# Edge lists of a graph layer: search, ranks and places moved beside the token stage and the key bias

**Profiler page.** The page is one execution under the profiler, slowest core; times in us unless marked ns, Lnnn a source line. Parts: engine busy times, 40 slices in busy tenths (PEclk is TensorE's granted clock), DMA queues, the critical chain, the costliest instruction groups (busy, mean ns, idle before and its releaser), DMA issues. The chain is left out here.

```text
span 1628.1 us, 20749 instructions
## 1 busy us (share of the span) xinstructions
PE 1052.7 (65%) x6876; PEld 569.2 (35%) x6935; DVE 907.4 (56%) x2556; ACT 584.0 (36%) x1106; POOL 245.0 (15%) x275
## 2 busy tenths in 40 slices
PE   3926999600555760355448687738777689777896
PEld 1512555300111550233213464414554543244432
DVE  2364444399766847766264343557667545635553
ACT  0402333200999600000035333403333257534574
POOL 1012333100000057777000000000000000000000
PEclk7957999855555665555579786957778799889998
DMA  3500000100000011111000300020000000000001
GB/s 57 115 0 1 1 0 0 52 0 0 1 1 1 1 18 8 9 9 8 2 0 1 52 7 1 1 53 1 0 1 1 1 0 1 1 1 0 1 1 26
DMA packets 35529, 17.60 MB, mean 11 GB/s; under 512 B 29548, under 2 KB 34668, under 8 KB 34924
## 3 DMA queue, kind: packets, MB, share of 16 engines
q1 hardware_dynamic: 26776, 13.93, 4.1%
q0 software_dynamic: 4640, 1.48, 1.2%
q10 hardware_dynamic: 4020, 1.02, 0.4%
HBM read 14.96 MB, written 1.46 MB: 10 GB/s over the span
## 5 line engine op out<-in xcount | busy, mean ns | idle before, releaser
L2290 POOL DMA_INDIRECT es_gs<-g_table,e_psrc x144 | 146.6, 1018 | 43.8 <-issue 43.8
L2204 PE MATMUL k_pp<-k_moved,k_hot_q 128*128 128x288 f16 x168 | 66.8, 398 | 78.8 <-ACT k_moved L2229 78.1
L2433 PE MATMUL es_cp<-e_turned_hot 128*128 128x128 bf16 x272 | 67.3, 426 | 65.4 <-DVE e_turned_hot L2350 65.4
L2219 ACT ACTIVATE k_apart<-k_iota_s,k_minus_col 128x144 f16<-128x144 f16 x168 | 67.7, 404 | 96.5 <-PEq L2106 96.5
L117 PE MATMUL a_spare<-zeros 128*128 128x512 bf16 x258 | 81.0, 402 | 9.9 <-PEq L1241 6.2
L2229 ACT ACTIVATE k_moved<-k_apart,k_d,k_minus_d 128x144 f16<-128x144 f16 x168 | 83.3, 497 | 0.0
L2350 DVE TENSOR_SCALAR e_turned_hot<-es_digits 128x136 bf16<-128x136 bf16 x512 | 58.4, 205 | 33.5 <-PE es_cp L2433 33.5
L2412 ACT ACTIVATE es_vals<-es_e 128x48 f32<-128x48 f32 x12 | 2.9, 243 | 195.4 <-DVE es_e L2358 195.4
L1855 DVE SCALAR_TENSOR_TENSOR m_conv<-m_raw,m_cw,m_conv 128x504 f32<-128x504 f32 (+2 forms) x96 | 70.6, 735 | 3.4
L2433 PEld LDWEIGHTS es_cp<-e_turned_hot 128*128 128x128 bf16 x272 | 40.0, 149 | 91.2 <-DVE e_turned_hot L2350 66.0
L1407 POOL TENSOR_TENSOR a_km<-a_k,a_headrow 64x1024 f32<-64x1024 f32 x32 | 59.9, 1889 | 64.3 <-ACT a_k L1533 60.5
(11 more groups left out here) (677 smaller groups left out, 2485.1 us busy)
## 6 DMA issues: line engine op xcount, KB each, us to landing
a_tgt<-in_L_attn_edge_index SPq DMA_DIRECT2D x2, 2048.0 KB
es_gs<-g_table,e_psrc POOLq DMA_INDIRECT x144, 2.5
k_ends<-in_L_ffn_edge_index SPq DMA_DIRECT2D x2, 1024.0 KB
fd_wide<-m_bounce SPq DMA_DIRECT2D x2, 1024.0 KB, 9.5
L_w<-in_L_ffn_W SPq DMA_DIRECT2D x6, 256.0 KB, 4.5
out_dram<-H SPq DMA_DIRECT2D x2, 504.0 KB
c_xs<-in_x ACTq DMA_DIRECT2D x4, 250.0 KB
c_xs<-in_x SPq DMA_DIRECT2D x4, 250.0 KB
```

The lines of the kernel that those rows point to most:

```text
L2204: pe.matmul(pp[:, 0:2 * SLOTS], hot_q[:, u, :], moved[:, u].rearrange("p k s -> p (k s)"), start=c == 0, stop=c == FIRST - 1).then_inc(sen ...
L2219: act.activation(apart[:, c % RING, :], iota_s[:, :], ACT.Square, bias=minus_col[:, c:c + 1]).then_inc(distant, 1)
L2290: pool.indirect_dma_start(out=gs[:, c, :], out_offset=None, in_=table, in_offset=bass.IndirectOffsetOnAxis(ap=psrc[:, c:c + 1], axis=0), b ...
L2433: last = pe.matmul(cp[:, 0:128], hot_l[:, 0, :, c], hot_l[:, 1, :, c], start=False, stop=False, skip_group_check=True)
```

**Old kernel.**

| what | us |
|---|---|
| time, median of 3 (1631.09 to 1638.88) | 1635.3 |
| the profiled execution, its own time | 1629.85 |
| its span in the profile | 1628.1 |
| TensorE / VectorE / ScalarE busy | 1052.7 / 907.4 / 584.0 |
| first matmul on the token weights starts | 35.50 |
| all loads of the tokens have landed (the queue's next loads are issued) | 38.74 |
| last store of the token stage on VectorE starts, takes | 90.01, 0.42 |
| key bias: VectorE's last operation starts; its result's copies are issued until | 131.51; 135.61 |
| attention's first operation starts | 137.21 |
| edge rows: the two loads are issued from; the first operation on them starts | 315.44; 322.69 |
| the ranks' first operation on the 168 candidates starts | 357.15 |
| an addition over 128x5376 on VectorE | 5.76 |

**Task.**

```python
h = (x_flat @ W_gat).reshape(M, HEADS, NUM_EXPERTS)
e = leaky_relu(a_src[src] + a_dst[dst], negative_slope=0.2)
ee = exp(e - segment_max(e, dst)[dst])
alpha = ee / (segment_sum(ee, dst)[dst] + 1e-16)
agg = segment_sum(h[src] * alpha[:, :, None], dst)
```

**Patch.** The edge search, and the running count that the ranks begin with, become the last part of VectorE's program in the token stage; the edge rows are loaded between the token pieces, and the small parameters are issued by two queues in place of one. ScalarE takes the token stage's copies, squares and stores. In the key bias TensorE makes the small product of the counts, VectorE adds its result (`edge_bases`) ahead of the key search's second part and works out ranks and places (`edge_ranks`) at the end, with a tree of additions in place of the strided reduction. Behind the attention the two earlier blocks are gone, and in the third VectorE makes all of `k_moved`.

```diff
+        edges = chip.edges
+        found, listed = sem("found"), sem("edges")
         @block.sync
         def _(sp):
             with nc.allow_non_contiguous_dma(reason="small parameters, one to a partition"):
-                for dst, src in loads:
+                for dst, src in loads[0::2]:
                     sp.dma_start(dst, src).then_inc(small, 16)
             for n in range(1, TURNS * STREAMS, 2):
+                if n == 5:
+                    sp.dma_start(edges.ends[:, 0, :], a["L0_ffn_edge_index"][0].rearrange("(p w) -> p w", p=128)).then_inc(listed, 16)
                 sp.dma_start(*piece(n)).then_inc(arrived[n], 16)
             sp.wait_ge(small, SMALL)
+            sp.wait_ge(listed, 32)
...
         @block.scalar
         def _(act):
+            with nc.allow_non_contiguous_dma(reason="small parameters, one to a partition"):
+                for dst, src in loads[1::2]:
+                    act.dma_start(dst, src).then_inc(small, 16)
             for n in range(0, TURNS * STREAMS, 2):
+                if n == 4:
+                    act.dma_start(edges.ends[:, 1, :], a["L0_ffn_edge_index"][1].rearrange("(p w) -> p w", p=128)).then_inc(listed, 16)
                 act.dma_start(*piece(n)).then_inc(arrived[n], 16)
             act.wait_ge(small, SMALL)
             with act.Fori(0, TURNS) as it:
-                for step in range(1, 5):
+                for step in range(6):
                     for s in range(STREAMS):
                         act.wait_ge(made[s], it * PE_STEPS + step + 1)
                         p = pp[s][step % 2]
-                        if step == 4:
+                        if step == 0:
+                            act.copy(z[:, s, 0, :], p[:, 0:N]).then_inc(fed[s], 1)
+                        elif step == 5:
+                            act.copy(chip.H[:, bass.ds((it * STREAMS + s) * SEQ, SEQ), :],
+                                     p[:, 0:SEQ * D].rearrange("p (i d) -> p i d", d=D)).then_inc(fed[s], 1)
+                        elif step == 4:
                             act.activation(z5[:, s].rearrange("t q b d -> t (q b d)"), p[0:T_IN, :], ACT.Tanh).then_inc(fed[s], 1)
                         elif step == 2:
                             act.activation(z[:, s, 0, :], p[:, 0:N], ACT.Tanh, bias=bias[:, 1:2]).then_inc(bent[s], 1)
                         else:
                             act.activation(z[:, s, 1, :], p[:, 0:N], ACT.Tanh,
                                            bias=bias[:, 0:1] if step == 1 else bias[:, 2:3]).then_inc(fed[s], 1)
+                    if step == 2:
+                        for s in range(STREAMS):
+                            act.wait_ge(bent[s], it + 1)
+                            act.activation(z[:, s, 0, :], z[:, s, 0, :], ACT.Square).then_inc(fed[s], 1)
         @block.vector
         def _(dve):
             chain = Chain(dve, own)
...
             chain.link(dve.memset(w[:, :, :], 0.0))
             chain.link(dve.memset(band[:, :, :], 0.0))
-            bring(0)
             dve.wait_ge(small, SMALL)
+            chain.link(dve.scalar_tensor_tensor(core[:, :], core[:, :], -1.0, core[:, :], ALU.mult, ALU.max))
+            chain.link(dve.tensor_scalar(raw[:, 2, :], raw[:, 2, :], core[:, 0:1], None, ALU.mult))
             for h in range(2):
                 r = slice(h * D, (h + 1) * D)
                 dve.tensor_copy(w[r, :, r], raw[r, :, :]).then_inc(armed, 1)
-            chain.link(dve.scalar_tensor_tensor(core[:, :], core[:, :], -1.0, core[:, :], ALU.mult, ALU.max))
             dve.wait_ge(eyes, 2)
...
-            squares(0)
             selectors(nc, chip, dve, sem("sel"), sel_rows)
-            store(0)
-            bring(1)
-            squares(1)
-            store(1)
+            edge_search(dve, Chain(dve, found), chip, edges, listed)
...
+        ranked, before, before_us = sem("ranked"), sem("before"), sem("before_us")
+        px = inner.enter_context(nc.psum_tensor("kb_px", [128, 512], F32))
+        edges = chip.edges
...
         @block.gpsimd
         def _(pool):
+            pool.memset(edges.before[:, :], 0.0).then_inc(before, 1)
+            pool.wait_ge(before, 1)
+            pool.affine_select(out=edges.before[:, :], in_=edges.before[:, :], compare_op=ALU.is_ge, fill=1.0, base=0,
+                               pattern=[[-1, 128]], channel_multiplier=1).then_inc(before, 1)
...
             dve.tensor_reduce(most[:, :], best[:, :], AX_X, ALU.max).then_inc(done, 1)
+            ranks = Chain(dve, ranked)
+            dve.wait_ge(before_us, 1)
+            edge_bases(dve, ranks, edges, px)
             dve.wait_ge(folded, 16)
             dve.wait_ge(done, 1)
...
             dve.tensor_copy(ebt[:, :], cp[0:HEADS, 0:ROWS]).then_inc(done, 1)
+            edge_ranks(dve, ranks, edges)
         @block.tensor
         def _(pe):
+            pe.wait_ge(before, 2)
+            pe.matmul(px[:, 0:PAIRS], edges.before[:, :], edges.cnt[:, :], start=True, stop=True).then_inc(before_us, 1)
             pe.wait_ge(fetched, 16)
...
+class Edges:
+    def __init__(self, nc, chip, a, ctx, work):
...
+        self.ends = self.cum[:, 0:2 * W].bitcast(I32).rearrange("p (k w) -> p k w", k=2)
+        self.t, self.key = chip.XT[:, 0:W], chip.SQ[:, :, :].rearrange("p i d -> p (i d)")[:, 0:W]
+        self.ind = chip.XT[:, 0:PAIRS * FIRST // 2].bitcast(BF16).rearrange("p (b j) -> p b j", b=PAIRS)
+def edge_search(dve, chain, chip, k, listed):
+    W, SEG = k.W, 128
+    link = chain.link
+    live, c2 = k.left[:, 0:W], k.left[:, W:W + ROWS]
+    src, dst = k.ends[:, 0, :], k.ends[:, 1, :]
+    chain.step(dve.memset(k.left[:, W + ROWS + FIRST:k.left.shape[1]], 0.0))
+    for b in range(4):
+        chain.step(dve.tensor_scalar(k.iota_t[:, b * 8:(b + 1) * 8], chip.iota8[:, :], float(8 * b), None, ALU.add))
+    dve.wait_ge(listed, 32)
+    link(dve.tensor_scalar(k.t, src, float(LAST), 1.0, ALU.min, ALU.add))
+    link(dve.scalar_tensor_tensor(k.key, dst, 4096.0, k.t, ALU.mult, ALU.add))
+    link(dve.scalar_tensor_tensor(k.key, dst, float(NODES), k.key, ALU.is_lt, ALU.mult))
+    link(dve.scalar_tensor_tensor(live, src, float(LAST), k.key, ALU.is_lt, ALU.mult))
+    link(dve.tensor_tensor(k.tail[:, :], k.key, live, ALU.subtract))
...
+    best(W // SEG, SEG, k.ck, 0, live)
+    for q in range(2):
+        best(4, W // 4, c2, 32 * q, live)
+    for r in range(W // SEG * 8, FIRST, 8):
+        best(1, ROWS, k.ck, r, c2)
+    A = lambda t: t[:, :]
+    S = [128, PAIRS, FIRST]
+    link(dve.tensor_scalar(A(k.lv), A(k.ck), 0.0, None, ALU.is_gt))
+    ends_of(link, dve, A(k.ck), A(k.d), A(k.s), A(k.bd), A(k.bs))
+    row_of(link, dve, A(k.s), A(k.bs))
+    whole(link, dve, A(k.bd), A(k.bd), 0.5, -0.25)
+    link(dve.scalar_tensor_tensor(A(k.d), A(k.bd), -128.0, A(k.d), ALU.mult, ALU.add))
+    link(dve.scalar_tensor_tensor(A(k.bd), A(k.bd), 1.0, A(k.lv), ALU.add, ALU.mult))
+    link(dve.tensor_scalar(A(k.bd), A(k.bd), 1.0, None, ALU.subtract))
+    link(dve.tensor_scalar(A(k.s), A(k.s), 2048.0, None, ALU.subtract))
+    link(dve.tensor_scalar(A(k.d), A(k.d), 1.0, None, ALU.add))
+    link(dve.tensor_tensor(k.ind, bc(A(k.bd).unsqueeze(1), S), bc(A(k.iota_t).unsqueeze(2), S), ALU.is_equal))
+    flat = k.ind.rearrange("p b j -> p (b j)")
+    link(dve.tensor_tensor_scan(k.cum[:, :], flat, flat, 0.0, ALU.add, ALU.max))
+    over = k.cum[:, FIRST - 1:PAIRS * FIRST:FIRST]
+    link(dve.tensor_copy(k.cnt[:, 0:1], over[:, 0:1]))
+    link(dve.tensor_tensor(k.cnt[:, 1:PAIRS], over[:, 1:PAIRS], over[:, 0:PAIRS - 1], ALU.subtract))
+def edge_bases(dve, chain, k, px):
+    S = [128, PAIRS, FIRST]
+    link = chain.link
+    over = k.cum[:, FIRST - 1:PAIRS * FIRST:FIRST]
+    cum = k.cum[:, :].rearrange("p (b j) -> p b j", b=PAIRS)
+    link(dve.tensor_copy(k.base[:, :], px[:, 0:PAIRS]))
+    link(dve.tensor_tensor(k.base[:, 1:PAIRS], k.base[:, 1:PAIRS], over[:, 0:PAIRS - 1], ALU.subtract))
+    link(dve.tensor_tensor(cum, cum, bc(k.base[:, :].unsqueeze(2), S), ALU.add))
+def edge_ranks(dve, chain, k):
+    W = k.W
+    link = chain.link
+    A = lambda t: t[:, :]
+    cum = k.cum[:, :].rearrange("p (b j) -> p b j", b=PAIRS)
+    link(dve.tensor_tensor(cum, cum, k.ind, ALU.mult))
+    half = PAIRS // 2
+    while half:
+        n = half * FIRST
+        link(dve.tensor_tensor(k.cum[:, 0:n], k.cum[:, 0:n], k.cum[:, n:2 * n], ALU.add))
+        half //= 2
+    rank = k.cum[:, 0:FIRST]
+    link(dve.tensor_scalar(A(k.lv), rank, float(CAP), None, ALU.is_le))
+    link(dve.scalar_tensor_tensor(A(k.lv), A(k.bd), 0.0, A(k.lv), ALU.is_ge, ALU.mult))
...
+    link(dve.tensor_tensor(k.left[:, W + ROWS:W + ROWS + FIRST], A(k.ck), A(k.lv), ALU.mult))
+def edge_lists(nc, chip, edges, psrc, lo1, hot, turned_hot):
...
+        @block.gpsimd
+        def _(pool):
+            pool.iota(iota_h[:, :], [[1, 128]], 1, 0, allow_small_or_imprecise_dtypes=True).then_inc(consts, 1)
```

(126 more changed lines are left out.)

8 lines of the change are left out of this document (3 added, 5 removed).

**After the run.** Faster: a run takes 4.9% less time than it did.

The changed kernel takes 1556.17 us (median of three, 1552.66 to 1558.19), against 1635.3 before: a ratio of 0.9514, with a 95% interval of 0.9469 to 0.956.

The account below looks back on a forecast made before the run. It took VectorE's chain behind the attention, with other engines idle, as on the path: 1635.3 less 92 (chain) less 16 (marks) plus 2 (token stage) plus 15 (key bias) gives 1544 us, range 1531 to 1557.

Parts of the forecast that it names:

- the edge chain: VectorE's work between the attention's last addition and the first mark: taken out, some 92 us go from the path.
- The marks: Loop of 168 turns behind the attention: with all three on VectorE, 0.61 us a turn, 102.5 in all, 16 us less.
- The key bias: Stage ahead of the attention: 15 us longer, by the added bases, mask and ranks.
- the ranks: VectorE at the key bias's end: about 14.6 us behind the last operation, of which 5 hide beside the copies.
- the token stage: Stage that takes in VectorE's edge search: counted 2 us longer, ending near 92 us where the last store ended at 90.4.
- the tokens' own chain: In the token stage: gains about 5 us by the earlier loads, pays about 3 for the squares.
- the squares: In the token stage: they follow all four tanhs, which costs the tokens about 3 us.
- The search: VectorE in the token stage: 56 us with small operations, comparison and count, from near 36 us to near 92.
- Its first part: The search proper on VectorE, without small operations, comparison and count: 31.5 us, given as 34.5 less 2.5 of merged operations.

**Why the prediction was right in its range, and where its sum went wrong.**

The main cause of the gain is the edge chain taken from behind the attention. Before, the last addition of the attention and the first mark lay 94.24 us apart, and VectorE worked all but alone between them (82.7 us busy), behind a wait of 7.1 us for the edge rows; after, they lie 1.64 us apart. With the search, the bases and the ranks put back behind the attention, and all else of the change kept, the kernel took 1605.1 us, a ratio of 0.985 to the kernel before, against 0.951 for the whole change; 80.7 us of the chain were back on the path, the key bias was 15 us shorter again and the token stage 2.5. So the move itself is worth some 61 us of the profiled execution; 13.6 us more come from the chain being shorter, by the early load, the merged operations and the tree. The prediction's 92 us for the two together measured 92.6.

The marks (the operations by which each of the 168 candidates is moved to its place) were forecast at 0.61 us a turn, 16 us less. They measured 104.2 us for the 168, 0.62 a turn, 14.6 us less. With this part alone in the old kernel the stretch was again 104.2 us, and the time fell to a ratio of 0.9915. The starts of back-to-back marks were the right price; their durations, 0.25 and twice 0.31 us, would have said 0.87 a turn.

The key bias was forecast 15 us longer, with the ranks hidden for 5 us beside the copies. It became 15.2 us longer (62.0 against 46.8).

The step that failed is the token stage. The prediction had the search end it near 92 us, +2, because the tokens' own chain was to gain 5 us by earlier loads and pay only 3 for the squares, and so to end ahead of the search. The search did as forecast, from 35.5 to 92.1. (Its first part, put at 31.5 us, took 31.6, though 34.5 less 2.5, as that figure was worked out, is 32.) But the tokens ended at 101.15, 10.7 us later than before, and they end the stage. The parts, from the traces:

- The first matmul on the weights came 4.4 us later (39.86 against 35.50), not 5 us earlier. Only SyncE's token pieces are issued earlier, from 11.99 where it was 16.48; ScalarE's, issued from 6.91 before, now come behind its half of the small parameters, from 12.23. The prediction left out that the change puts 2 MB of edge rows among the token pieces, and that ScalarE, which now makes the copies, has to issue its loads first. One issue of 1 MB held it for 7.8 us and the two pieces behind it for 12.5, until 37.65. With ScalarE freed of these three issues the kernel took 1551.9 us, and the first matmul still started at 40.06: the pieces came late and were copied slowly beside the search. With the edge rows issued only once the first four pieces had landed as well, the kernel took 1547.1 us, the first matmul started at 30.03 and the stage ended at 91.1. So the order of the loads, with ScalarE's queue, is the cause of the late start, and together they cost the stage 10 us against what the same work can do. The order alone, with ScalarE's queue left as it was, was not tried.
- From the first matmul on the weights to the first on the last bias the two turns took 14.2 and 11.8 us, where they took 12.2 and 10.2: 3.6 us more. Of these, 2.7 are TensorE's waits for the squares behind all four tanhs, 1.37 in each turn, where its 24 matmuls ran without a wait before; some 3 were forecast. The other 0.9 was not taken apart.
- Between the turns 1.3 us were added, which the prediction put at nothing. ScalarE makes the stores of the first turn, loads its table (1.28 us) and only then makes the first copies of the second, and TensorE waited 0.84 us for them. Before, VectorE made stores and copies, and TensorE ran on.
- The stage's last sixteen matmuls took 5.78 us where they took 4.59, 1.2 more, at a lower granted clock: 0.58 of full speed between 95 and 100 us, where it was 0.77 between 85 and 90 before. They took 4.16 us both with the search put back behind the attention and with ScalarE freed of its three issues, where the search stays beside the tokens. So this part does not follow from the search; why the clock differs was not tried.

The matmuls between, on the bias and behind it, come to the same within 0.2 us. A pair on the bias takes 1.12 us at a granted clock of 1.00 (2.4 GHz) and 2.06 at 0.50 (1.2 GHz); each kernel has two of the slow pairs, before one in either turn, after both in the second.

That the time still lies in the range is partly luck. The token stage alone was missed by 8.7 us and the marks by 1.4; the median ended 0.8 us inside the upper edge, and one of the three executions, with 1558.19 us, outside.

The Trainium skill says in "DMA: Bandwidth & Descriptors", section "Issuing engines are not separate DMA queues", that loads started by different engines run on the same 16 DMA engines and interleave. The trace agrees: two token pieces issued ahead of the edge rows were copied from 32.85 us in the change and from 35.15 with ScalarE freed, when the search began on the rows at 35.52 and 34.74; with the rows held back they were copied from 27.58. The section adds that starting them from several engines saves only issue time, usually small beside the transfer; here an issue took 7.8 us with token pieces still under way and 0.84 for two with these landed, so the measurement decides.

What is left of the miss lies behind the marks, in the same program. The stages up to the end of the marks are 81.3 us shorter, the medians 79.1. What follows them took 1092.6 to 1108.2 us in the profiled executions of the six kernels, and a difference of two single executions holds that spread. In the three kernels with the search beside the tokens the retention stage took 68.5 to 71.8 us, at a granted clock of 0.72 to 0.76, and 64.2 at 0.85 in the three without; whether the earlier stages bring that about was not tried, so it stays open whether this belongs to the change.

**What to carry to other kernels.**

Work that needs nothing of the stage ahead is worth its length on the path when it moves beside a stage in which its engine idles, less what the work adds to the new places: here 79 us less 15 in the key bias and 2.5 in the token stage. Price what is left by the wait that ends the new place, here the tokens and the key bias. Count the loads that move with it as work too: order them by who waits, and keep large issues off the queue of an engine that computes. Here the two together gave 10 us of the token stage, and the second alone no gain that could be measured. A back-to-back loop is priced by the distance of its starts, not by the durations of its operations.

**What the hardware showed that was not expected.**

An issue is not a fixed price. The two loads of the edge rows took 5.85 us on SyncE's queue and 7.82 on ScalarE's when they were issued behind token pieces still under way, and 0.84 together when these had landed. Issued 10 to 12 us later they were in place at the same time, 35 us.

With ScalarE freed of its late issues, GpSimd copied two token pieces just as VectorE began the search. The copies took 1.29 and 2.67 us, where one takes 0.61 otherwise. The second began at 36.39, behind the start of VectorE's first operation on two inputs (36.00, 2.58 us), and ended 0.5 us behind its end; VectorE's two operations of that kind took 2.58 us each instead of 2.29. The Trainium skill, "GPSIMD Engine Reference", section "Specifications", has GpSimd share its interfaces to the memory with VectorE, with contention where VectorE's instructions have two inputs; the second copy's row agrees.
